# A graph network on one core: the ordering of the nodes moved from the attention stage to the projection stage

## The diff under test

The arrays, the semaphores and the operations of the ordering go to the projection stage. GpSimd's iotas and memsets and the preparation of the edge ends stand in the stage that prepares weights; counting runs with tiles 0 to 3, classes with tile 5, positions with tile 6, the inversion from tile 7 on with two chunks a tile (three a tile before). The last chunks' matmuls and the reading of the list come with the last tiles. The masks have arrays of their own in place of a part of `m_all`. The ordering takes one PSUM bank, so that the projected values have one bank in place of two; the weights of the values share the memory of a later weight, and some arrays of the grouping stage lie elsewhere.

```diff
-            v_w = [sb(f"w_v_{p}", [P, KC, D], F32R) for p in ("hi", "lo")]
+        v_w = attn_w
 ...
+            def count_chunks(c):
+                return range(2 * c, 2 * c + 2) if 0 <= c < 4 else ()
+            def order_chunks(c):
+                return range(2 * (c - 7), min(2 * (c - 7) + 2, NCH)) if c >= 7 else ()
 # ScalarE, projection
                 def step(a):
                     at(deviation, a.later(3))
                     at(rank_src, a.later(1))
                     at(high, a.later(1))
+                    for j in order_chunks(a.c - 1):
+                        lanes(j)
                     at(rank_dst, a.later(1))
 # VectorE, projection
-                    nc.vector.tensor_tensor(row[b][:, 0:D], qkv[2][b][0:T, :], v_bias[:, :], ALU.add).then_inc(p_v, 1)
+                    nc.vector.tensor_tensor(row[b][:, 0:D], qkv[2][0][0:T, :], v_bias[:, :], ALU.add).then_inc(p_v, 1)
 ...
+                def step_all(a):
+                    step(a)
+                    for j in count_chunks(a.c):
+                        count_ones(j)
+                    if a.c == 5:
+                        classes()
+                    if a.c == 6:
+                        positions()
+                    for j in order_chunks(a.c):
+                        order_ones(j)
+                    if a.c == 18:
+                        list_nodes()
                 if ahead:
                     steps_ahead(norms, *ahead, ET, UN)
+                    edge_ends()
                     return
 # TensorE, projection
-                    if not a.early(2):
-                        pe.wait_ge(free, a.t - 1)
-                    product(qkv[n][b], hi[side][b], lo[side][b], w).then_inc(p_mm[n], 1)
+                    deep = len(qkv[n])
+                    if not a.early(deep):
+                        pe.wait_ge(free, a.t - deep + 1)
+                    product(qkv[n][a.buf(deep)], hi[side][b], lo[side][b], w).then_inc(p_mm[n], 1)
 ...
                     at(turn, a.later(1))
+                    for j in count_chunks(a.c - 1):
+                        count(j)
+                    if a.c == 6:
+                        shift_rows()
+                    for j in order_chunks(a.c - 1):
+                        order_nodes(j)
                     if a.exists():
                         project(a, 1)
                         project(a, 2)
 # arrays of the projection
-                qkv = [[ps1(f"p_{n}{b}") for b in range(2)] for n in "qkv"]
+                qkv = [[ps1(f"p_{n}{b}") for b in range(d)] for n, d in zip("qkv", (2, 2, 1))]
+                order_ps = ps1("p_order")
 # attention stage: the calls of the ordering are gone from each engine, as on ScalarE:
                     at(keep_total, a.later(2))
-                    lanes_at(a.c, 0)
                     at(high_wv, a.later(3))
-                    lanes_at(a.c, 1)
 # attention stage, GpSimd
-                nc.gpsimd.iota(node_i[:, :], [[P, NC]], base=0, channel_multiplier=1).then_inc(c_made, 1)
-                nc.gpsimd.iota(lane_i[:, :], [[1, P]], base=0, channel_multiplier=0).then_inc(c_made, 1)
-                nc.gpsimd.memset(ones[:, :], 1.0).then_inc(c_made, 1)
-                nc.gpsimd.memset(before[:, :], 1.0).then_inc(c_made, 1)
-                pool.wait_ge(c_made, 4)
-                nc.gpsimd.affine_select(out=before[:, :], in_=before[:, :], compare_op=ALU.is_gt, fill=0.0,
-                                        base=0, pattern=[[1, P]], channel_multiplier=-1).then_inc(c_made, 1)
```

More of the change, by code:

```diff
@@ L207, in build @@
         neigh_b = sb("neigh_b", [P, 2 * D])
+        node_of = sb("node_of", [P, NC], I32)
+        ones, before = sb("ones", [P, P]), sb("before", [P, P])
         with ExitStack() as ph:
             sb, ps = holder(ph)
-            v_w = [sb(f"w_v_{p}", [P, KC, D], F32R) for p in ("hi", "lo")]
             q_bias, k_bias, v_bias = (sb(f"{n}_bias", [T, D]) for n in "qkv")
@@ L241, in build, with cols @@
             p_rank = [sem("p_rank_src"), sem("p_rank_dst")]
+            CE, CN = 5, 4
+            NCH = -(-NC // CN)
+            ends_i = sb("ends_i", [T, 2 * ET], I32)
+            part_i = sb("part_i", [P, NC], I32)
+            end_lane, end_col = sb("end_lane", [T, 2 * ET], BF16), sb("end_col", [T, 2 * ET], BF16)
+            node_i, lane_i = sb("node_i", [P, NC], I32), sb("lane_i", [P, P], I32)
+            lane, lane_col = sb("lane", [P, P], BF16), sb("lane_col", [P, 1])
+            valid, alone_f, used_f = sb("valid", [P, NC]), sb("alone_f", [P, NC]), sb("used_f", [P, NC])
+            run_alone, run_used = sb("run_alone", [P, NC]), sb("run_used", [P, NC])
+            totals, shifts = sb("totals", [P, 2]), sb("shifts", [P, 3])
+            pos_lane, pos_col = sb("pos_lane", [P, NC], BF16), sb("pos_col", [P, NC], BF16)
+            c_made, c_lane, c_end, c_one, c_count = (sem(f"c_{n}") for n in ("made", "lane", "end", "one", "count"))
+            c_f, c_run, c_tot, c_shift, c_off, c_pos = (sem(f"c_{n}") for n in ("f", "run", "tot", "shift", "off", "pos"))
+            c_eq, c_held, c_lanes, c_inv, c_node = (sem(f"c_{n}") for n in ("eq", "held", "lanes", "inv", "node"))
+            def cols(j):
+                return min(CN, NC - CN * j)
+            def count_chunks(c):
+                return range(2 * c, 2 * c + 2) if 0 <= c < 4 else ()
+            def order_chunks(c):
+                return range(2 * (c - 7), min(2 * (c - 7) + 2, NCH)) if c >= 7 else ()
             project_sems = list(part_sems)
@@ L336, in rank_dst, with lanes @@
                     rank(a, 1)
+                def lanes(j):
+                    n = cols(j)
+                    act.wait_ge(c_eq, j + 1)
+                    if j >= 2:
+                        act.wait_ge(c_inv, j - 1)
+                    nc.scalar.activation(held[j % 2][:, 0:n, 1, :], one_col[j % 2][:, 0:n, 0:80], ACT.Copy, scale=lane_col[:, 0:1]).then_inc(c_lanes, 1)
                 def norms(a):
@@ L465, in norms, with edge_ends @@
                     at(low, a.later(1))
+                def edge_ends():
+                    dve.wait_ge(c_made, 2)
+                    nc.vector.tensor_copy(lane[:, :], lane_i[:, :]).then_inc(c_lane, 1)
+                    nc.vector.tensor_copy(lane_col[:, :], node_i[:, 0:1]).then_inc(c_lane, 1)
+                    nc.vector.tensor_scalar(valid[:, :], node_i[:, :], float(N), None, ALU.is_lt).then_inc(c_lane, 1)
+                    nc.vector.tensor_scalar(part_i[0:T, 0:2 * ET], edge_i[:, :, :].rearrange("p j t -> p (j t)"), P - 1, None, ALU.bitwise_and).then_inc(c_end, 1)
+                    nc.vector.tensor_scalar(ends_i[:, :], edge_i[:, :, :].rearrange("p j t -> p (j t)"), 7, None, ALU.logical_shift_right).then_inc(c_end, 1)
+                    dve.wait_ge(c_end, 2)
+                    nc.vector.tensor_copy(end_lane[:, :], part_i[0:T, 0:2 * ET]).then_inc(c_end, 1)
+                    nc.vector.tensor_copy(end_col[:, :], ends_i[:, :]).then_inc(c_end, 1)
+                    dve.wait_ge(c_end, 4)
+                    dve.wait_ge(c_lane, 3)
@@ new lines, in count_ones @@
+                def count_ones(j):
+                    b = j % 2
+                    if j >= 2:
+                        dve.wait_ge(c_count, j - 1)
+                    for out_, key in ((one_row, end_lane), (one_col, end_col)):
+                        last = nc.vector.tensor_tensor(out_[b][0:T, :, :],
+                                                       lane[0:T, :].rearrange("p (o c) -> p o c", o=1).to_broadcast([T, CE, P]),
+                                                       key[:, CE * j:CE * (j + 1)].rearrange("p (t o) -> p t o", o=1).to_broadcast([T, CE, P]),
+                                                       ALU.is_equal)
+                    last.then_inc(c_one, 1)
@@ new lines, in classes @@
+                def classes():
+                    dve.wait_ge(c_count, 8)
+                    nc.vector.scalar_tensor_tensor(alone_f[:, :], count_ps, 0.0, valid[:, :], ALU.is_equal, ALU.mult).then_inc(c_f, 1)
+                    nc.vector.scalar_tensor_tensor(used_f[:, :], count_ps, 0.0, valid[:, :], ALU.is_gt, ALU.mult).then_inc(c_f, 1)
+                    dve.wait_ge(c_f, 2)
+                    nc.vector.tensor_tensor_scan(run_alone[:, :], ones[:, 0:NC], alone_f[:, :], 0.0, ALU.mult, ALU.add).then_inc(c_run, 1)
+                    nc.vector.tensor_tensor_scan(run_used[:, :], ones[:, 0:NC], used_f[:, :], 0.0, ALU.mult, ALU.add).then_inc(c_run, 1)
+                    dve.wait_ge(c_run, 2)
+                    nc.vector.tensor_copy(totals[:, 0:1], run_alone[:, NC - 1:NC]).then_inc(c_tot, 1)
+                    nc.vector.tensor_copy(totals[:, 1:2], run_used[:, NC - 1:NC]).then_inc(c_tot, 1)
@@ new lines, in positions @@
+                def positions():
+                    dve.wait_ge(c_shift, 2)
+                    nc.vector.tensor_scalar(shifts[:, 0:3], shift_ps, 1.0, None, ALU.subtract).then_inc(c_off, 1)
+                    dve.wait_ge(c_off, 1)
```

(177 more changed lines are left out.)

16 lines of the change are left out of this document (removed).

## The program it belongs to

```python
xn = layernorm(x) * g + b
q, k, v = xn @ Wq + bq, xn @ Wk + bk, xn @ Wv + bv
ws = sum_over_head(q[src] * k[dst]) * SCALE * edge_attr     # 8 heads
att = segment_softmax(ws, src)
x1 = layernorm(x + x + (segment_sum(att * v[dst], src) @ W1 + b1) @ W2 + b2)
h = relu(diag * (x1 @ W0_1) + segment_sum(ew * (x1 @ W1_1)[src], dst) + gb1)
h = relu(diag * (h @ W0_2) + segment_sum(ew * (h @ W1_2)[src], dst) + gb2)
out = layernorm(x1 + (h + x1) * 0.5)
```

## Where the time went without the edit

| what | value |
|---|---|
| median of 3 runs | 1384.79 us (1382.97 to 1386.74) |
| profiled execution: its own time, its span | 1387.09 us, 1385.4 us |
| TensorE busy | 1138.5 us, 82% |
| VectorE busy | 839.7 us, 61% |
| ScalarE busy | 585.6 us, 42% |
| GpSimd busy | 847.5 us, 61% |
| mean granted TensorE clock | 0.911 of full speed |
| busy of 50 us in 150 to 200 us (projection): TensorE, VectorE, ScalarE, GpSimd | 44.1, 28.9, 26.7, 33.3 us |
| busy of 50 us in 450 to 500 us (attention): the same | 43.2, 39.6, 22.6, 19.7 us |

### Its profile

One profiled execution on the slowest core, in us unless ns is written; L12 is line 12 of the kernel. 1 busy time (PEld: TensorE's weight loads), 2 busy tenths in 40 slices (PEclk: granted clock), 3 DMA queues, 4 the chain that ended last, 5 costly groups with the idle time before them and its releaser, 6 DMA issues. The chain is left out here.

```text
span 1385.4 us, 17174 instructions
## 1 busy us (share of the span) xinstructions
PE 1138.5 (82%) x5127; PEld 874.2 (63%) x5127; DVE 839.7 (61%) x1995; ACT 585.6 (42%) x973; POOL 847.5 (61%) x835
## 2 busy tenths in 40 slices
PE   3488988947588899983899958895999799999996
PEld 1366766735467678861677736673666688777774
DVE  2555555528677876621677724443677587767675
ACT  2334555613034444420445414432344465555563
POOL 7066666429377355646766556774665487777752
PEclk8699999977579999995899979997999899999998
DMA  8133333232123633345554412223444224444431
GB/s 211 51 80 89 87 90 88 73 93 87 38 74 78 87 87 99 83 120 157 165 149 138 135 41 70 74 78 90 148 143 129 64 86 129 137 137 134 136 100 57
DMA packets 89097, 142.46 MB, mean 103 GB/s; under 512 B 41571, under 2 KB 41861, under 8 KB 88755
## 3 DMA queue, kind: packets, MB, share of 16 engines
q0 software_dynamic: 54384, 88.49, 24.1%
q1 hardware_dynamic: 33257, 50.37, 12.1%
q10 hardware_dynamic: 1364, 2.50, 0.7%
HBM read 101.24 MB, written 61.82 MB: 118 GB/s over the span
## 5 line engine op out<-in xcount | busy, mean ns | idle before, releaser
L1594 POOL DMA_INDIRECT out<-n_s,node_of x79 | 80.6, 1020 | 141.9 <-ACT n_s L1654 106.7
L186 PE MATMUL n_mm<-w_dense_hi,n_hi 128*128 128x512 f32 (+1 forms) x316 | 139.0, 440 | 10.7 <-PEq L156 8.3
L186 PE MATMUL n_mm<-w_slot_hi,n_hi 128*128 128x512 f32 (+1 forms) x316 | 131.1, 415 | 6.0 <-DVE n_s L1730 6.0
L186 PE MATMUL n_mm<-w_dense_lo,n_hi 128*128 128x512 f32 (+1 forms) x316 | 126.7, 401 | 0.0
L186 PE MATMUL n_mm<-w_dense_hi,n_lo 128*128 128x512 f32 (+1 forms) x316 | 126.3, 400 | 0.0
L186 PE MATMUL n_mm<-w_slot_hi,n_lo 128*128 128x512 f32 (+1 forms) x316 | 124.9, 395 | 0.0
L186 PE MATMUL n_mm<-w_slot_lo,n_hi 128*128 128x512 f32 (+1 forms) x316 | 124.7, 395 | 0.0
L1578 POOL TENSOR_TENSOR n_xs<-n_xs,half_c 128x512 f32<-128x512 f32 (+1 forms) x79 | 102.7, 1299 | 1.9
L328 ACT ACTIVATE waste<-key_row,key_col 125x2500 bf16<-125x2500 f32 x40 | 94.7, 2368 | 5.7 <-PEq L156 5.7
L1560 POOL DMA_INDIRECT n_xs<-in_x,node_of x79 | 79.6, 1008 | 25.4 <-issue 25.4
L1546 POOL DMA_INDIRECT node_fields<-table,node_of x79 | 79.5, 1006 | 23.8 <-issue 23.2
(11 more groups left out here) (315 smaller groups left out, 3348.1 us busy)
## 6 DMA issues: line engine op xcount, KB each, us to landing
neigh<-c_res SPq DMA_DIRECT2D x60, 224.0 KB
vrow<-by_src SPq DMA_DIRECT2D x20, 224.0 KB
xrow<-x_by_src SPq DMA_DIRECT2D x20, 224.0 KB
x_new<-u SPq DMA_DIRECT2D x20, 224.0 KB
z_rows<-z SPq DMA_DIRECT2D x20, 224.0 KB
z_rows<-h_z SPq DMA_DIRECT2D x20, 224.0 KB
m_all<-in_L_gnn_W SPq DMA_DIRECT2D x3, 1024.0 KB, 10.9
later_w<-in_L_gnn_W POOLq DMA_DIRECT2D x4, 512.0 KB, 4.5
```

What stands on the lines that cost most here:

```text
L186: last = nc.tensor.matmul(bank[0:m, :], a[:, k, 0:m], b[:, k, :], start=(n == 0), stop=(n == 3 * KC - 1))
L1594: self.pool.indirect_dma_start(out, bass.IndirectOffsetOnAxis(ap=node_of[0:m, c:c + 1], axis=0), s2[c % NS][0:m, :], None, bounds_check=se ...
```

## Measured

The kernel now needs 3.1% more time.

| | before | after |
|---|---|---|
| median | 1384.97 us (1382.97 to 1386.74, 4 runs) | 1427.08 us (1425.61 to 1429.82, 4 runs) |
| ratio to before | | 1.0307, 95% interval 1.0284 to 1.0329 |
| span of the profiled execution | 1385.4 us | 1423.9 us |

What follows compares the result with a forecast made beforehand. The prediction took GpSimd to end the attention stage and to set the projection's tile period of 11.7 us. Its sum was 1384.8 − 2 (attention) + 2 (projection), about 1385 us, range 1378 to 1394 us.

Steps and rivals of the forecast that it cites:

- Attention: TensorE's relief does not count, GpSimd ends the stage: Attention stage: TensorE may finish some 30 us earlier, but all beyond GpSimd's end at 626.6 us is worth nothing.
- Attention gains 1 to 3 us: Attention stage: about 1 us of iotas and memsets leaves GpSimd, whose other operations may run slightly faster; 1 to 3 us together.
- The single bank of the projected values costs nothing: Projection stage: the bank is read several us before TensorE writes it again, so it costs nothing.
- The work added to VectorE mostly fits, 1 to 4 us in all: Projection stage: most added work fits before VectorE's waits; 1 to 4 us for delayed rows, slowed GpSimd and edge-end preparation.
- 3.3 us of masks against waits of VectorE: Projection stage: two chunks a tile cost 3.3 us in nine to ten tiles, just ahead of VectorE's waits for gathered rows.
- 3.9 us of slack at GpSimd's rank: Projection stage: the rank is ready at 223.2 us and GpSimd takes it at 227.1 us.
- The way to a slower kernel: VectorE becomes the limit, 0.9 us a tile, 1397 us: Projection stage: VectorE, with fixed latencies behind ScalarE, adds about 0.9 us in each of 14 tiles; any slower kernel had chance 0.26.

## Afterwards

### Why the prediction was wrong

The main cause: the change closed a ring of waits through VectorE, ScalarE and TensorE in the projection stage. A tile there took 11.7 us and takes 17.0 us once the inversion of the ordering runs with it. The stage grew by 52.5 us, of which 39.7 us go when the ring is opened; the attention stage gave back 13.8 us, and the kernel is 42 us slower (1427.1 against 1385.0 us). With ScalarE's two scaled copies a tile moved from behind the high parts to the head of its tile, and all work kept, it took 1384.7 us; with TensorE's small matmuls moved behind v instead, 1383.7 us.

Point by point:

- *Attention: TensorE's relief does not count, GpSimd ends the stage.* Right. ScalarE's last row came 27 us earlier in the stage, and GpSimd still ended it.
- *Attention gains 1 to 3 us.* Too small: it gained 13.8 us, 1.0 us of it by the set-up that left. I had allowed little for GpSimd's list being slowed by a busy neighbour. With mask operations alone put back on VectorE, GpSimd's list grew from 248.5 to 257.9 us and the kernel's ratio to before from 0.999 to 1.007. In the kernel before the list took 261.7 us; the last 3.8 us of the difference stay open.
- *The single bank of the projected values costs nothing.* Right: put alone into the kernel before it measured 0.9992 of before, with an interval that holds 1.
- *The work added to VectorE mostly fits, 1 to 4 us in all.* This is the step that failed. I summed durations against slacks: 3.3 us of masks against waits of VectorE, 3.9 us of slack at GpSimd's rank. A slack is read off the old chain of waits, and the change adds waits between engines. It put ScalarE's copies at the end of a row of operations, with the rank sum and the high parts ahead of them, that starts only with statistics which VectorE takes after the masks, and it put TensorE's small matmuls, which need the copies, ahead of k, which VectorE needs before its next masks. Each link looks harmless, as the masks that are copied are those of the tile before. The ring is 7.4 us of VectorE, 4.2 of ScalarE and 5.4 of TensorE, 17.0 us, while TensorE waits 5.1 us in each tile, VectorE 4.7 and GpSimd 6.4. No engine is saturated: in the tiles with the inversion VectorE is busy for 62% of the time and TensorE for 70%.
- *The way to a slower kernel: VectorE becomes the limit, 0.9 us a tile, 1397 us.* The mechanism is real but was not what was measured. With the ring opened (the copies moved) VectorE is the limit at 13.1 us a tile, 1.3 us over before: over four tiles it is busy for 45.35 of 52.3 us and otherwise waits only for ScalarE. The projection still takes 12.8 us more (254.8 against 242.0). The attention stage's gain pays for that, and the sum is no change, 0.999. So the total of 1385 us that I gave fits the kernel with the ring opened, by two errors that cancel there: a projection cost and an attention gain that are both some 10 us larger than I had them.

Both sizes have to do with VectorE's masks and GpSimd's instructions slowing each other. In the projection a mask of 128 by 512 takes 0.68 us where no multiply of GpSimd runs, 1.78 us in the changed kernel, where the multiply (1.46 us) runs beside it, and 2.62 us in the kernel with the ring opened, where it starts at 209.58 us beside the row store and the multiply ends at 211.64 us. Both slow masks end some 0.55 us behind the multiply. The last one's 1.9 us over 0.68 us is more than the 1.3 us a tile that the projection is over before. By the Trainium skill, page "SBUF — State Buffer", section "Who interferes with whom", a VectorE instruction with two SBUF inputs contends with a GpSimd instruction that reads SBUF; the masks have two such inputs, and the trace agrees. That the mask of 2.62 us begins 0.74 us ahead of the multiply is not explained by the runs: the mask before it took its 0.48 us beside the same row store.

### What to carry to other kernels

When work moves into a software pipeline of several engines, write down for each new wait what stands ahead of it in that engine's program, and follow the links until they end or come back; the length of a ring over its tiles is the period, whatever the busy shares say. Put a small producer for another engine at the head of its tile, where its input is already there, or its consumer at the end. Adding durations to slacks holds only for work that brings no new wait.

### What the runs showed of the hardware

TensorE's clock made the ring longer. In the tile whose wait of 5.13 us ends at 237.09 us it was granted half, and came back within the tile; in six tiles running (203 to 292 us) the first 3.5 to 4 us behind that wait were at 0.50. The columns are the stretch, its us, busy us and instructions of TensorE, its weight loads, VectorE, ScalarE and GpSimd, then granted clock, DMA share and GB/s:

```profile
232.00:237.00 5.00, 0.00 (x0) 0.00 (x0) 3.17 (x12) 4.11 (x7) 2.12 (x3) 0.73 0.35 99
237.00:241.00 4.00, 3.91 (x15) 3.30 (x16) 0.80 (x2) 2.75 (x3) 2.12 (x2) 0.50 0.26 59
241.20:245.00 3.80, 3.80 (x18) 3.04 (x17) 2.46 (x3) 0.00 (x0) 1.69 (x2) 1.00 0.20 63
```

0.50 is 1.2 GHz of 2.4 GHz. The first matmuls of k follow each other every 0.43 us there and the last every 0.23 us, so that its twelve matmuls take 4.5 us in place of some 2.8 us (twelve times 0.23): 1.7 us of the 17.0 us, by this estimate. With the ring opened the granted clock was 1.00 over four tiles with the inversion (199.9 to 252.2 us).

GpSimd's indirect DMAs in the attention stage took longer to issue with VectorE's masks there. Of the stores that come twenty times each, the one to `by_dst` took 1222 ns on average without the masks and 1363 ns with them, the first of those to `table` 1203 and 1282 ns. In the kernel before, with the real masks, they took 1255 and 1364 ns: the two groups together 52.4 us, against 48.5 us without masks and 52.9 us with them put back.
